# Interleaving half of the V projection with the layer norm, and choosing the PSUM buffer of attention times V by head

### What does this kernel compute?

```python
xn = _layernorm(x, axis=-1)
qkv = einsum('bsd,ed->bse', xn, qkv_w) + qkv_b        # q, k, v: 16 heads of 64
scores = einsum('bhqe,bhke->bhqk', q, k) / sqrt(64)
attn = softmax(scores, axis=-1)
out = einsum('bhqk,bhke->bhqe', attn, v)              # then the output projection
...
h = gelu(einsum('btd,edf->ebtf', xn, w1) + b1)        # every expert, all tokens
y = einsum('ebtf,efd->ebtd', h, w2) + b2
output = einsum('ebtd,bte->btd', y, comb)             # comb: top-2 softmax weights
x = x + attention(xn) + output
```

### Which lines change?

It makes two edits. The first half of V is split into functions, and from the third layer norm tile on, the V tile of two tiles earlier is emitted after the transposed copy of each tile; its weights are streamed after the second tile. The last two V tiles of this half, and the second half of V, follow the layer norm. The second edit gives a group of attention times V the PSUM page `2 + h01` (by the head in the pair); it was `2 + (gq + 2 * h01) % 2` (by the query tile).

```diff
--- before.py
+++ after.py
@@ -283,6 +283,32 @@
     LNC = [(0, 1, 2, 3, 13, 14), (20, 21, 22, 23, 24, 25)]
 
     xnT_r = xnT[:, :].rearrange("p (d t) -> p d t", d=ND)
+
+    vst = {"last_mm": None, "evacs": [], "wt": None}
+
+    def v_stream(nh):
+        wdep = [] if nh == 0 else [vst["last_mm"]]
+        wtoks = [stream(wdep, wvbf[:, k * 1024:(k + 1) * 1024],
+                        d_wv[nh][:, k * 1024:(k + 1) * 1024]) for k in range(4)]
+        vst["wt"] = tmax(*wtoks)
+
+    def v_fill(nh, tt):
+        page, hh = 2, tt % 2
+        deps = tmax(ln_tok[tt], vst["wt"], pdeps(page, hh))
+        tk = None
+        for dt in range(ND):
+            tk = mm(deps if dt == 0 else [],
+                    half(page, hh),
+                    xnT_r[:, dt, tt * 128:(tt + 1) * 128],
+                    wvbf[:, dt * 512:(dt + 1) * 512],
+                    start=(dt == 0), stop=(dt == ND - 1), inc=(dt == ND - 1))
+        vst["last_mm"] = tk
+        dst = v_ap[:, tt, nh * 8:(nh + 1) * 8, 0:64]
+        src = half(page, hh).rearrange("p (h c) -> p h c", h=8)
+        ev = act(tmax(tk, t_vones), dst, src, AF.Identity)
+        pread(page, hh, ev)
+        vst["evacs"].append(ev)
+
     for tt in range(NT):
         pp = tt % 2
         cNS, cNM, cS2, cR, cVA, cIV = (cols[:, j:j + 1] for j in LNC[pp])
@@ -320,33 +346,19 @@
         pgr = pgb[page][:, 0:1024].rearrange("p (d c) -> p d c", d=ND)
         ln_tok[tt] = act([tp], xnT_r[:, :, tt * 128:(tt + 1) * 128], pgr, AF.Identity)
         pread(page, 0, ln_tok[tt])
+        if tt == 1:
+            v_stream(0)
+        if tt >= 2:
+            v_fill(0, tt - 2)
 
     ln_all = ln_tok[NT - 1]
 
-    v_last_mm = None
-    v_evacs = []
-    for nh in range(2):
-        wdep = [] if nh == 0 else [v_last_mm]
-        wtoks = [stream(wdep, wvbf[:, k * 1024:(k + 1) * 1024],
-                        d_wv[nh][:, k * 1024:(k + 1) * 1024]) for k in range(4)]
-        wt = tmax(*wtoks)
-        for tt in range(NT):
-            page, hh = 2, tt % 2
-            deps = tmax(ln_tok[tt], wt, pdeps(page, hh))
-            tk = None
-            for dt in range(ND):
-                tk = mm(deps if dt == 0 else [],
-                        half(page, hh),
-                        xnT_r[:, dt, tt * 128:(tt + 1) * 128],
-                        wvbf[:, dt * 512:(dt + 1) * 512],
-                        start=(dt == 0), stop=(dt == ND - 1), inc=(dt == ND - 1))
-            v_last_mm = tk
-            dst = v_ap[:, tt, nh * 8:(nh + 1) * 8, 0:64]
-            src = half(page, hh).rearrange("p (h c) -> p h c", h=8)
-            ev = act(tmax(tk, t_vones), dst, src, AF.Identity)
-            pread(page, hh, ev)
-            v_evacs.append(ev)
-    v_ready = tmax(*v_evacs)
+    v_fill(0, NT - 2)
+    v_fill(0, NT - 1)
+    v_stream(1)
+    for tt in range(NT):
+        v_fill(1, tt)
+    v_ready = tmax(*vst["evacs"])
 
     comb_tok = [None] * NT
     p_w2c = None
@@ -523,7 +535,7 @@
                 exp_ready = tmax(*exp_toks[h01])
                 for qt in range(QC // 128):
                     gq = qc * (QC // 128) + qt
-                    page = 2 + (gq + 2 * h01) % 2
+                    page = 2 + h01
                     deps = tmax(exp_ready, v_ready, pdeps(page, 0),
                                 aot_free[ring] if (h01 == 0 and qc == 0 and qt == 0)
                                 else None)
```

### What does the profiler show before the change?

How to read it: one execution, slowest core, us unless ns; L and a number is a source line. 1 busy time by engine, 2 the same in 40 slices (tenths; PEclk the granted TensorE clock), 3 DMA queues, 4 the chain that set the end, 5 groups by cost and what they waited for, 6 DMA issues and landing times.

```text
span 6231.6 us, 68463 instructions; the slowest of 8 cores (6205.3 to 6231.6 us)
## 1 busy us (share of the span) xinstructions
PE 5190.9 (83%) x24635; PEld 2273.3 (36%) x24976; DVE 1870.1 (30%) x3355; ACT 1499.2 (24%) x2678; POOL 8.8 (0%) x20
## 2 busy tenths in 40 slices
PE   2566867767767689999999999998999999999998
PEld 1222323323223234444444444443444444444343
DVE  2344253352452512222221222222222222222222
ACT  3232423414415332202202112112022021121120
POOL 0000000000000000000000000000000000000000
PEclk9756656656566589999999999999999999999899
DMA  2000000000000014444443444444444444434344
GB/s 80 13 1 7 4 4 8 1 7 8 1 7 4 1 58 139 145 136 143 145 142 134 140 147 134 142 142 171 133 142 142 142 135 145 147 128 148 122 152 146
DMA packets 162586, 583.55 MB, mean 94 GB/s; under 512 B 18754, under 2 KB 18882, under 8 KB 162258
## 3 DMA queue, kind: packets, MB, share of 16 engines
q1 hardware_dynamic: 159954, 570.76, 27.9%
q0 software_dynamic: 2304, 8.39, 0.3%
HBM read 570.69 MB, written 8.39 MB: 93 GB/s over the span
## 4 chain that ended last, share of the span: by engine, by line
PE 68%; DMA 13%; issue 8%; DVE 7%; ACT 4%; DVEq 0%; another core or an unknown queue 0%; SPq 0%; ACTq 0%; POOL 0%; POOLq 0%
PE pg L216 67%; DMA stg<-w 11%; DVE mqparts L466 3%; ACT attnT L229 3%; DVE w2bf L209 1%; DVE mqbf L478 1%; DVE cols L475 1%; DVE w1bf L209 1%; PE pg L484 1%; DMA y<-fout 1%; DMA stg<-wqk 0%; DVEq L89 0%; PE pg L222 0%; ACT xsq L229 0%; ACT cols L229 0%
## 5 line engine op out<-in xcount | busy, mean ns | idle before, releaser
L216 PE MATMUL pg<-xnT,w1bf 128*128 128x512 bf16 x8027 | 1836.3, 389 | 194.8 <-DVE w1bf L209 180.5
L216 PE MATMUL pg<-h_sb,w2bf 128*128 128x512 bf16 x8028 | 1791.0, 383 | 37.6 <-DVE ysc L737 28.3
L229 ACT ACTIVATE h_sb<-pg,b1r_sb 128x512 bf16<-128x512 f32 x1024 | 703.4, 687 | 2427.7 <-PE pg L216 2335.2
L216 PEld LDWEIGHTS pg<-xnT,w1bf 128*128 128x128 bf16 x8192 | 815.7, 100 | 1213.1 <-issue 310.2
L216 PEld LDWEIGHTS pg<-h_sb,w2bf 128*128 128x128 bf16 x8192 | 804.1, 98 | 1021.0 <-issue 114.2
L209 DVE CAST w1bf<-stg 128x1024 bf16<-128x1024 f32 x512 | 355.3, 694 | 1386.4 <-DMA stg<-w 1386.4
L466 DVE TENSOR_REDUCE mqparts<-pg 128x1 f32<-128x1024 f32 x512 | 591.2, 1217 | 366.4 <-PE pg L216 366.4
L209 DVE CAST w2bf<-stg 128x1024 bf16<-128x1024 f32 x512 | 355.5, 694 | 979.6 <-DMA stg<-w 979.6
L229 ACT ACTIVATE attnT<-pg 128x512 bf16<-128x512 f32 x1024 | 505.3, 782 | 167.5 <-PE pg L216 167.5
L216 PE MATMUL pg<-kh,qh 64*128 64x512 bf16 x1024 | 445.9, 612 | 7.4 <-ACT kh L229 7.4
L216 PE MATMUL pg<-qh,kh 65*128 65x512 bf16 x1024 | 435.2, 527 | 18.2
(11 more groups left out here) (66 smaller groups left out, 895.2 us busy)
## 6 DMA issues: line engine op xcount, KB each, us to landing
stg<-w SPq DMA_DIRECT2D x1024, 512.0 KB, 4.0
xring<-x SPq DMA_DIRECT2D x16, 512.0 KB, 3.4
stg<-wqk SPq DMA_DIRECT2D x32, 256.0 KB, 2.8
fxr<-x SPq DMA_DIRECT2D x16, 512.0 KB, 4.2
y<-fout POOLq DMA_DIRECT2D x16, 512.0 KB, 4.8
stg<-wv SPq DMA_DIRECT2D x8, 512.0 KB, 4.5
stg<-proj SPq DMA_DIRECT2D x8, 512.0 KB, 4.4
b1r_sb<-b1r SPq DMA_DIRECT2D x1, 128.0 KB
```

What stands on the lines that cost most here:

```text
L216: e.matmul(o, l, r, start=s, stop=t),
L229: e.activation(o, i, f, bias=bi, scale=sc, accum_out=a),
```

### How long did it take before?

| | |
|---|---|
| time, median of 2 runs | 6302.48 us (6217.5 to 6387.46) |
| the profiled execution's own time | 6233.11 us |
| its span, slowest core | 6231.6 us |
| spans of the 8 cores | 6205.3 to 6231.6 us |
| TensorE matmul busy | 5190.9 us (83%) |
| VectorE busy | 1870.1 us (30%) |
| ScalarE busy | 1499.2 us (24%) |
| mean granted TensorE clock | 0.849 |
| first and last start of attention times V | 419.9 us, 2218.1 us |

### What did the forecast say?

Attention was taken as bound by ScalarE's exponentials and TensorE's V groups alternating. 6233 + 177 (page hand-overs) + 12 (V half) = 6422 us, with a little for the clock 6425 us; range 6345 to 6500.

### Did it help?

Change in run time: +3.9%.

| | before | after |
|---|---|---|
| time, median | 6221.36 us (10 runs) | 6460.62 us (12 runs) |
| lowest | 6214.93 us | 6446.21 us |
| ratio, 95% interval | | 1.0389 (1.0369 to 1.0409) |
| the profiled execution's own time | 6233.11 us | 6479.95 us |
| its span, slowest core | 6231.6 us | 6478.3 us |

The kernel became slower by 239 us (6460.62 - 6221.36). In some executions the cores of one die are granted a lower TensorE clock and take longer: the medians in the table are over all runs, the ratios and the times quoted further on leave those executions out, and a trace that holds such a die is read on core 5 of the other.

The account below looks back on a forecast made before the run.

Parts of the forecast that it names:

- The mechanism: Attention: groups of a head share one page and wait for its reader; longer V groups lengthen the block, 177 us.
- The size of a hand-over: Between V groups of a head: 0.92 us of idle TensorE, three times per head, 5.5 us per block, 177 us.
- The clock: Attention times V: gaps may keep the clock low, adding some tens of us; only a little was allowed for it.
- The strongest way to end not slower: Rested TensorE runs V groups at higher clock, saving 60 us; V hides in layer norm: 6314 us; within 2%, chance 0.16.
- The V half: V interleaved into the layer norm: 48 us more, 36 us less, net 12 us slower.
- The tile period of the layer norm: Layer norm: ScalarE waits for V matmuls, then copies, adding 2.75 us to each of 14 tiles, 38 us.
- the weight stream placed ahead of the third tile: Layer norm: streaming V weights there delays the third tile by about the 5.90 us saved elsewhere.
- the two tiles that remain: Behind the layer norm: the two V tiles left over from the interleaved half cost some 4 us.

### Why was the prediction right, and which terms were off?

The forecast was 6425 us, with a range of 6345 to 6500; the measured median is 6460.62 us. The mechanism was right, two terms were too small, and one error worked the other way.

**The main cause.** The rule that gives each head one PSUM page makes TensorE wait for VectorE between the groups of a head. Put into the kernel before by itself, it lengthens the stretch from the first to the last group of attention times V by 213.8 us (2011.7 against 1797.9 us on the same core), and the kernel takes 6438.56 to 6457.59 us. With each head's groups alternating between two banks of its page, the stretch is 1792.8 us and the time 6227.12 and 6233.02 us. So it is the wait for the bank, not the page by head.

**Where it lies.** The forecast was that ScalarE's exponentials of the next block cannot start before the V groups and new scores, so that whatever delays the groups delays the block. That held. On core 5 the time from a block's first V group to the next matmul behind its last one, summed over the 32 blocks, went from 220.3 to 421.5 us, 201 of the 213.5 us by which the stretch grew in the kernel with both edits. ScalarE's idle time before the exponentials went from 167.5 to 321.9 us; that counts only the 24 blocks whose exponentials follow another block of the same head pair. ScalarE and VectorE were both far from full (24% and 30% busy), and the loss still went through, since it stands in the one stretch where the engines wait for each other.

**The size of a hand-over.** The forecast was 0.92 us for the group's last result, the reciprocal, the scaling and the release, six times a block, 177 us in all. Measured from start to start a group takes 1.85 us, of which 0.88 us is the group itself, so 0.97 us. Six of these over 32 blocks are 186 us; with the mean of all 192, 1.87 us, they are 190 us. Adding up the chain from the rows of a kernel in which it was still hidden was off by 5 to 7%.

**The clock.** The forecast said that gaps may keep the clock low, left this at "some tens of us" beside the sum and put 3 us into the predicted time; this was the mis-sized step. Of the 213.5 us that the changed kernel's stretch grew by, the hand-overs explain 186 to 190 us; by this subtraction 23 to 27 us are left, and the clock fits them, but no run shows that they are all the clock's: 12 us of the growth lie outside the V groups. Before, the eight groups ran nearly without a break and the mean clock in them was 0.56 to 0.79, rising from 0.50 to 1.00 in the block read; with the gaps it was 0.50 in all 32 blocks. That the clock does act here was shown by filling the gaps with matmuls whose results nobody reads: the granted clock went to 0.82 to 0.86 in the two blocks read, a group took 0.50 us instead of 0.88 us, and the stretch lost 74 us although TensorE had more to do. The strongest way to end not slower that the forecast named, TensorE resting between groups and running them faster, is the opposite of what happened. The Trainium skill (TensorE: Matmul & The Clock Gate, Part 1: The HAM clock gate) says that the gate follows how busy TensorE has been of late; the trace agrees (0.50 with gaps, 0.82 to 0.86 with the same gaps filled).

**The V half.** Interleaved alone, V made the first group of attention times V start 17.4 us later (438.1 against 420.7 us); the total's ratio, 1.0006 (0.997 to 1.0043), cannot tell this from nothing. The forecast was 12 us slower: 48 us more in the layer norm and behind it, 36 us less where the half stood before. The tile period of the layer norm grew nearly as forecast: on core 5 from 5.74 us to a mean of 8.58 us, 2.84 against 2.75, as ScalarE must wait for the V matmuls before it can go on. There are 13 such periods between the third tile and the last, 37 us, where 14 were counted, 38 us. But the weight stream placed ahead of the third tile delayed that tile by about 9.4 us (its transposes came 15.11 us behind the second's, 46.20 - 31.09, instead of 5.74), not 5.9, since the tile's own load stands in the same queue behind all four weight pieces. And the time from the last tile's transposes to the start of the gate shrank by 29 us (79.2 to 49.8 us), not by 32, the 36 less the 4 of the two tiles that remain. Together that is 37 + 9.4 - 29.4 = 17 us, which is what was measured; the forecast was 5 us short.

**The sum.** On core 5 the stretch adds 213.5 us and the later start 17.5 us; what follows it came out 6 us shorter, and the span grew by 225.1 us. The forecast growth was 192 us (6425 - 6233), 33 us short of that: 9 to 13 us of hand-over, the 23 to 27 us left for the clock less the 3 that were put in, 5 us of V, less the 6 us. The medians of the slowest core's time grew by 239 us, 14 us more than core 5; no reading here shows why. Some of the miss did not show: the forecast was counted from one execution of 6233 us, 12 us above the median before, so it ended 36 us below the median after and not 47. That is luck, and small beside the 239 us.

**What stays open.** Which part of the 23 to 27 us is the clock and which other small shifts was not separated by a run; and no run shortened the hand-over itself, so that it scales with VectorE's two instructions was not tried.

### What carries over to other kernels?

A buffer index in a loop is a schedule: before choosing it by the outer variable, ask whether two consecutive groups then share a buffer, and price each such pair by the whole chain from the last matmul to the release, not by the reader's busy time (here 0.97 us against 0.45 us of VectorE work). If the buffer must go by the outer variable, give it two banks; here that removed the wait, though it left the scores four banks instead of six. Work placed into an in-order queue to fill another engine's idle time costs whatever the queue's owner waits for; here a tile of the layer norm took 2.84 us longer for matmuls that TensorE had time for, because ScalarE had to wait for them and copy their result.

### What did the runs show of the hardware that was not expected?

With gaps of 0.81 us between groups TensorE stayed at 1.2 GHz (0.50) through the 13 us of a block's groups, in all 32 blocks, though in the kernel before the same groups without these gaps had brought it to 2.4 GHz (1.00 in the last 1.3 us of the block read); filling the gaps with matmuls whose results nobody reads took 74 us off the 2011 us of attention's stretch.

The granted clock that a row gives can disagree with the pace of the matmuls in it. In the kernel before, the windows at the layer norm and at the V matmuls behind it (columns as above) read 1.00:

```profile
60.00:110.00 50.00, 8.10 (x64) 6.19 (x64) 17.68 (x26) 25.43 (x54) 0.00 (x0) 1.00 0.27 92
...
117.00:131.00 14.00, 13.67 (x51) 5.72 (x53) 0.00 (x0) 3.60 (x6) 0.00 (x0) 1.00 0.00 1
```

yet in that second window the V copies came 3.17 us apart at first (120.57 to 123.74 us) and 1.73 us apart later, and the median V matmul took 634 ns up to 124 us and 379 ns from 125 to 131 us (timeline of the kernel before):

```profile
126.91 0.60 ACT L229 ACTIVATE v_sb<-pg 128x512 bf16<-128x512 f32 x1 [1.13 <-PE pg L216]
128.64 0.60 ACT L229 ACTIVATE v_sb<-pg 128x512 bf16<-128x512 f32 x1 [1.13 <-PE pg L216]
```

Which of the two is at fault no run shows. The pace of the first tiles, not the clock in the row, was the right price for the interleaved V matmuls: on core 5 they took 3.1 to 3.6 us a tile, beside about 1 us of transposes in a period of 8.58 us.
